# Edge matmuls of the last two units by halves, an identity matmul that joins relu(node) + x in PSUM, and partial sums added on the way out of PSUM

## The chip, the cores and the metric

One Trainium2 chip, eight cores, one launch. Each core works by itself on its own 1024 of the 8192 nodes; the cores exchange nothing. The metric is the device time of the slowest core, in microseconds.

## The reference

```
pos = (adj > 0);  neg = (adj < 0)                         # 8192 x 8192, x is 8192 x 128, fp32
node = concat([pos @ x, neg @ x]) @ node_weight + node_bias
edge = (adj @ x) @ edge_weight + edge_bias
out  = layernorm(x + relu(node) + edge)                   # over the 128 features, eps 1e-5
```

The adjacency of these inputs has no negative entry, so `neg @ x` is zero. The kernel finds that out at run time and leaves out a second pass.

## The kernel before, in words

A core's 1024 rows are two blocks (`b` = 0, 1) of 512 columns of the transposed adjacency. Each block is 16 units (`u`) of four tiles of 128 x 512; the 32 units come in a fixed `order`, and `g` counts them. The last two, `g` = 30 and 31 (`ALL - 2`, `ALL - 1`), are units of the last block, `LAST`.

For every unit SP loads `raw` (1 MB). ACT rounds it to `adj_hi` (fp32r) and, off the way, sums relu(-adj) to look for negatives. VectorE makes `mask` (adj > 0) and `adj_lo` = raw - adj_hi. TensorE accumulates in PSUM, per tile, two matmuls of 512 columns for the mask (`times_mask`: x_hi and x_lo times mask, into `mask_ps[b]`) and three for the edge (`times_adj`: x_hi times adj_hi, x_hi times adj_lo, x_lo times adj_hi, into `edge_ps[b]`). `x_hi`, `x_lo` are the halves of x. When a block is summed, its sums are copied to SBUF and multiplied by the weights (`project`: four 128-column blocks, each fp32 and recorded as two matmuls).

The order on each engine is written out by hand, with semaphores between engines. Each engine takes its own instructions in that order. At the end, before the change:

- TensorE: mask of units 30 and 31; edge of unit 30, all 512 columns; the total of the negatives; `project_node(LAST)`; then the edge of unit 31 by halves of 256 columns: the first half into `edge_ps[LAST]`; half of the second into another bank, `rest_ps`; `project_edge(LAST)` of all four blocks (the second two of them then lack unit 31, which `rest_ps` holds); the remainder of the second half; `project_rest`.
- ACT: `evict_edge(LAST)`, all 512 columns; `evict_rest` (256 columns of `rest_ps`); the square roots of both halves.
- VectorE: copy of the mask sums; flag; `add_node` (bias, then relu and x, into `summed`); `add_edge` of 512 columns; moments of the first half; `add_rest` of 256 columns; moments of the second half; normalise of the first half, of the second half.
- SP: a store of each half when it is normalised.

A branch for adjacencies with negatives follows. It isn't taken here.

Of the kernel before, what the change touches and what calls it, by code (L numbers as in the profile page):

```python
# [51 lines left out]
def adj_resnorm(nc, adj, x, w_node, b_node, w_edge, b_edge, out):  # L52
# [42 lines left out]
    with ExitStack() as stack:  # L95
# [6 lines left out]
        def semaphore(name):  # L102
            return stack.enter_context(nc.semaphore(name))
# [17 lines left out]
        rest_support = sbuf("rest_support", [P, COLS], F32)  # L121
        w_pos_sb = sbuf("w_pos_sb", [P, F], F32)
# [40 lines left out]
        first_half_done = semaphore("first_half_done")  # L163
        edge_evicted = semaphore("edge_evicted")
        rest_evicted = semaphore("rest_evicted")
        node_projected = semaphore("node_projected")
        edge_projected = semaphore("edge_projected")
        rest_projected = semaphore("rest_projected")
# [5 lines left out]
        rest_added = semaphore("rest_added")  # L174
# [124 lines left out]
        @block.gpsimd  # L299
        def _(pool):  # L300
            pool.memset(eps_sb[:], EPS).then_inc(constants_set, 1)
            pool.memset(ones[:], 1.0).then_inc(constants_set, 1)

        @block.scalar
        def _(act):
# [21 lines left out]

            def evict_rest():
                span = slice(HALF * P, COLS)
                act.activation(rest_support[:, span], rest_ps[:, span], ACT.Copy).then_inc(rest_evicted, 1)  # L330
# [29 lines left out]
            act.wait_ge(first_half_done, 1)  # L360
            evict_edge(LAST)
            act.wait_ge(split_used, through(ALL - 1))
            evict_rest()
# [10 lines left out]
        def _(dve):  # L374
# [47 lines left out]
            def add_edge(b):  # L422
                dve.tensor_tensor(summed[:], summed[:], edge_out_ps[b][:], ALU.add).then_inc(edge_added, 1)

            def add_rest():
                half = slice(HALF, SUBS)
                dve.tensor_tensor(summed[:, half], summed[:, half], rest_out_ps[:, half], ALU.add).then_inc(rest_added, 1)

            def mean_and_var(s0, s1):
                for s in range(s0, s1):  # L430
                    dve.bn_stats(stats[:, s], summed[:, s])
# [6 lines left out]
            def normalise(s0, s1, nth):  # L438
                dve.wait_ge(std_ready, nth)
                dve.reciprocal(rstd[:, s0:s1], std[:, s0:s1]).then_inc(rstd_ready, 1)  # L440
                dve.wait_ge(rstd_ready, nth)
                if nth > 1:

                    dve.wait_ge(stored, 16 * (1 if nth <= len(rounds) else nth - 1))
                for s in range(s0, s1):
                    last = dve.tensor_scalar(normed[:, s], summed[:, s], mean_var[:, s, 0:1], rstd[:, s:s + 1],  # L446
                                             ALU.subtract, ALU.mult)
                last.then_inc(normed_ready, 1)
# [51 lines left out]
            with dve.If(dve.value_load(none_negative[0:1, 0:1]) == 0):  # L500
                for k in range(ALL):
                    g = ALL + k
                    b = k // UNITS
                    dve.wait_ge(raw_loaded[g % RAW_RING], arrivals(g))

                    dve.wait_ge(mask_used, through(g - MASK_RING))
                    dve.tensor_scalar(mask[:, g % MASK_RING], raw[:, g % RAW_RING], 0.0, None,
                                      ALU.is_lt).then_inc(mask_ready, 1)
                    if k % UNITS == UNITS - 1:

                        dve.wait_ge(mask_used, through(g))
                        dve.tensor_copy(mask_support[:], neg_ps[:]).then_inc(mask_evicted, 1)
                        add_node(b, BLOCKS + b + 1)
                        dve.wait_ge(node_added, BLOCKS + b + 1)
                        add_edge(b)
                        dve.wait_ge(edge_added, BLOCKS + b + 1)
                        if b == LAST:
                            add_rest()
                            dve.wait_ge(rest_added, 2)
                        mean_and_var(0, SUBS)  # L520
                        normalise(0, SUBS, len(rounds) + b + 1)

        @block.tensor
        def _(pe):
# [19 lines left out]
            def project(into, support, weights, s0=0, s1=SUBS):  # L544

                for s in range(s0, s1):
                    mm = pe.matmul(into[:, s], support[:, s * P:(s + 1) * P], weights[:], start=True, stop=True)  # L547
                return mm
# [5 lines left out]
            def project_edge(b):  # L554
                pe.wait_ge(edge_evicted, b + 1)
                project(edge_out_ps[b], edge_support, w_edge_sb).then_inc(edge_projected, 1)
# [9 lines left out]
            for g in range(ALL):  # L566
                b, u = order[g]
                for i, (t0, t1) in enumerate(pieces(g)):
                    pe.wait_ge(x_lo_ready, x_needed(g, t1 - 1))
                    if g < ALL - 1:  # L570
                        pe.wait_ge(mask_ready, piece(g, i))
                        times_mask(mask_ps[b], mask[:, g % MASK_RING], u, t0, t1)
                    if g == ALL - 2:

                        pe.wait_ge(mask_ready, through(ALL - 1))
                        times_mask(mask_ps[LAST], mask[:, (ALL - 1) % MASK_RING], UNITS - 1, 0, TILES)
                    pe.wait_ge(lo_ready, piece(g, i))
                    if g < ALL - 1:
                        times_adj(edge_ps[b], g, t0, t1, first=(u, t0) == (0, 0),
                                  last=(b, u, t1) == (0, UNITS - 1, TILES)).then_inc(split_used, 1)  # L580
                if g == FIRST_DONE + PROJECT_AT:
                    pe.wait_ge(weights_loaded, 5 * 16)
                    project_node(0)
                    project_edge(0)
# [14 lines left out]
            with pe.If(pe.value_load(none_negative[0:1, 0:1]) == 0):  # L599
                for k in range(ALL):  # L600
# [6 lines left out]
                    times_mask(neg_ps, mask[:, g % MASK_RING], u, 0, TILES)  # L607
                    if u == UNITS - 1:
# [40 lines left out]
```

## Time and profile before

| | |
|---|---|
| median of 3 runs | 175.1 us (174.23 to 175.29) |
| span of the profiled execution (core 3, the slowest) | 172.2 us; no device time of its own is recorded beside it |
| spans of all cores | 168.1 to 172.2 us |
| TensorE matmul busy | 158.1 us, 92% of the span |
| VectorE, ACT busy | 132.9 and 132.8 us, 77% each |
| HBM read | 38.08 MB, 224 GB/s over the span |

Times in the views below are microseconds from the first instruction of core 3. PE is TensorE, PEld its weight loads, DVE is VectorE, ACT ScalarE, SP the queue that issues the DMAs. A row of the timeline is start, duration, engine, line, operation, and what it writes and reads.

### The profile page before, as it was taken

To read this page: it belongs to the slowest core of one execution; us is meant where nothing else is said; L and a number is where in the kernel's file an instruction comes from. 1 tells how busy PE (TensorE), PEld (TensorE's weight loads), DVE (VectorE), ACT (ScalarE), POOL (GpSimd) and SP (SyncE) were. 2 spreads that over 40 slices of the span, in tenths; PEclk is the share of its full clock that TensorE was granted. 3 is DMA by queue.
4 is the path that set the end of the run, shared out by engine and by line. 5 is a ranking of instruction groups with operands and counts; after the bars stand their busy time and mean duration, and the time that the engine had idled before them with its cause. 6 is when DMAs were issued, how large, how long until landed. Compare 5 with 4: busy or idle time off the path is not lost.

```text
span 172.2 us, 1893 instructions; the slowest of 8 cores (168.1 to 172.2 us)
## 1 busy us (share of the span) xinstructions
PE 158.1 (92%) x698; PEld 127.5 (74%) x698; DVE 132.9 (77%) x128; ACT 132.8 (77%) x121; POOL 0.3 (0%) x6
## 2 busy tenths in 40 slices
PE   7198999993999999999999999999999999999970
PEld 2075888872777888888888888888888888888860
DVE  1095998824699968999998999899779979983344
ACT  4155979915699959999989999999998189996020
POOL 0000000000000000000000000000000000000000
PEclk9969999999699999999999999999999999999995
DMA  4799997399846999798989977868778633400002
GB/s 68 195 349 306 323 359 163 42 264 335 280 200 229 277 335 312 246 335 306 324 257 321 321 274 259 266 257 257 244 259 270 249 145 118 190 0 0 0 0 70
DMA packets 8219, 38.75 MB, mean 225 GB/s; under 512 B 912, under 2 KB 2064, under 8 KB 4752
## 3 DMA queue, kind: packets, MB, share of 16 engines
q1 hardware_dynamic: 8208, 38.60, 69.3%
q8 instruction: 7, 0.11, 0.3%
q14 instruction: 4, 0.03, 0.1%
HBM read 38.08 MB, written 0.52 MB: 224 GB/s over the span
## 4 chain that ended last, share of the span: by engine, by line
PE 73%; DMA 15%; SPq 5%; issue 2%; DVE 2%; ACT 1%; DVEq 0%
DMA raw<-adj 15%; PE mask_ps L528 14%; PE mask_ps L529 14%; PE edge_ps L539 14%; PE edge_ps L540 14%; PE edge_ps L541 14%; SPq L256 4%; PE edge_out_ps L547 1%; PE node_out_ps L547 1%; DVE mask L387 1%; SPq L235 1%; ACT relu_out L314 0%; PE mask_ps L547 0%; DVE normed L446 0%; SPq L240 0%
## 5 line engine op out<-in xcount | busy, mean ns | idle before, releaser
L394 DVE TENSOR_TENSOR adj_lo<-raw,adj_hi 128x2048 fp32r<-128x2048 f32 (+2 forms) x39 | 74.3, 1906 | 8.5 <-ACT adj_hi L323 7.8
L323 ACT ACTIVATE adj_hi<-raw 128x2048 fp32r<-128x2048 f32 (+2 forms) x39 | 62.4, 1604 | 20.9 <-DMA raw<-adj 19.3
L314 ACT ACTIVATE relu_out<-raw 128x2048 bf16<-128x2048 f32 x32 | 60.6, 1895 | 0.0
L528 PE MATMUL mask_ps<-mask,x_hi 128*128 128x512 f32 x128 | 51.4, 401 | 7.2 <-DVE mask L387 7.2
L387 DVE TENSOR_SCALAR mask<-raw 128x2048 fp32r<-128x2048 f32 (+2 forms) x39 | 40.2, 1030 | 17.2 <-DMA raw<-adj 13.9
L539 PE MATMUL edge_ps<-adj_hi,x_hi 128*128 128x512 f32 (+1 forms) x132 | 51.5, 390 | 0.4 <-DVE adj_lo L394 0.4
L540 PE MATMUL edge_ps<-adj_lo,x_hi 128*128 128x512 f32 (+1 forms) x132 | 51.0, 386 | 0.0
L529 PE MATMUL mask_ps<-mask,x_lo 128*128 128x512 f32 x128 | 51.0, 398 | 0.0
L541 PE MATMUL edge_ps<-adj_hi,x_lo 128*128 128x512 f32 (+1 forms) x132 | 50.8, 385 | 0.0
L528 PEld LDWEIGHTS mask_ps<-mask,x_hi 128*128 128x128 f32 x128 | 24.6, 192 | 13.9 <-issue 8.9
L539 PEld LDWEIGHTS edge_ps<-adj_hi,x_hi 128*128 128x128 f32 x132 | 25.1, 191 | 6.8 <-DVE adj_lo L394 2.0
L541 PEld LDWEIGHTS edge_ps<-adj_hi,x_lo 128*128 128x128 f32 x132 | 25.1, 190 | 5.0
L540 PEld LDWEIGHTS edge_ps<-adj_lo,x_hi 128*128 128x128 f32 x132 | 25.1, 190 | 4.7
L529 PEld LDWEIGHTS mask_ps<-mask,x_lo 128*128 128x128 f32 x128 | 24.8, 193 | 5.0
L379 DVE TENSOR_TENSOR x_lo<-x_stage,x_hi 128x1024 fp32r<-128x1024 f32 x7 | 8.5, 1218 | 0.0
L308 ACT ACTIVATE x_hi<-x_stage 128x1024 fp32r<-128x1024 f32 x7 | 7.3, 1042 | 0.0
L314 ACT ACTIVATION_READ_ACCUMULATOR relu_out<-raw 128x1 f32 x32 | 6.0, 188 | 0.0
L334 ACT ACTIVATE std<-mean_var,eps_sb 128x2 f32<-128x2 f32 (+1 forms) x3 | 0.9, 296 | 6.3 <-DVE mean_var L435 6.3
L326 ACT ACTIVATE edge_support<-edge_ps 128x512 f32<-128x512 f32 x2 | 1.2, 588 | 5.9 <-PE edge_ps L541 5.9
L565 PE MATMUL mask_ps<-warm 128*128 128x512 bf16 x8 | 3.6, 631 | 1.2 <-DVE warm L450 1.2
L565 PEld LDWEIGHTS mask_ps<-warm 128*128 128x128 bf16 x8 | 1.0, 142 | 2.8 <-issue 1.6
L379 DVE TENSOR_TENSOR x_lo<-x_own,x_hi 128x128 fp32r<-128x128 f32 (+2 forms) x3 | 1.5, 510 | 2.0 <-ACT x_hi L308 2.0
(32 smaller groups left out, 27.1 us busy)
## 6 DMA issues: line engine op xcount, KB each, us to landing
raw<-adj SPq DMA_DIRECT2D x27, 1024.0 KB, 6.7
raw<-adj SPq DMA_DIRECT2D x8, 512.0 KB, 11.5
x_stage<-x SPq DMA_DIRECT2D x7, 512.0 KB, 9.5
raw<-adj SPq DMA_DIRECT2D x4, 256.0 KB, 7.2
x_own<-x SPq DMA_DIRECT2D x1, 256.0 KB, 5.9
out<-normed SPq DMA_DIRECT2D x1, 256.0 KB, 2.0
out<-normed SPq DMA_DIRECT2D x2, 128.0 KB, 1.8
x_own<-x SPq DMA_DIRECT2D x1, 192.0 KB, 6.9
```

Of the source, the lines that this page charges most:

```text
L256: sp.dma_start(raw[:, g, cols(t0, t1)], adj[b, u, :, cols(t0, t1)]).then_inc(head_loaded[piece(g, i) - 1], 16)
L308: act.activation(x_hi[:, slice(*x_pieces[n])], x_raw(n), ACT.Copy).then_inc(x_hi_ready, 1)
L314: act.activation(relu_out[:, g % 2], raw[:, g % RAW_RING], ACT.Relu, scale=NEG_SCALE, accum_out=neg_sums[:, g:g + 1]).then_inc(negatives_a ...
L323: act.activation(adj_hi[:, g % SPLIT_RING, span], raw[:, g % RAW_RING, span], ACT.Copy).then_inc(hi_ready, 1)
L379: dve.tensor_tensor(x_lo[:, span], x_raw(n), x_hi[:, span].bitcast(F32), ALU.subtract).then_inc(x_lo_ready, 1)
L387: dve.tensor_scalar(mask[:, g % MASK_RING, span], raw[:, g % RAW_RING, span], 0.0, None, ALU.is_gt).then_inc(mask_ready, 1)
L394: dve.tensor_tensor(adj_lo[:, g % SPLIT_RING, span], raw[:, g % RAW_RING, span], adj_hi[:, g % SPLIT_RING, span].bitcast(F32), ALU.subtrac ...
L528: pe.matmul(into[:], x_tile(x_hi, u, t), mask_unit[:, cols(t, t + 1)], start=first, stop=False)
L529: mm = pe.matmul(into[:], x_tile(x_lo, u, t), mask_unit[:, cols(t, t + 1)], start=False, stop=last)
L539: pe.matmul(into[:, rows], x_tile(x_hi, u, t), hi, start=first and t == t0, stop=False)
L540: pe.matmul(into[:, rows], x_tile(x_hi, u, t), lo, start=False, stop=False)
L541: mm = pe.matmul(into[:, rows], x_tile(x_lo, u, t), hi, start=False, stop=last and t == t1 - 1)
```

## The change

On TensorE both last units are now done by halves: the first halves of units 30 and 31 go into `edge_ps[LAST]`, then the second halves of both into `rest_ps`. Between them lies the projection of the first half alone (two blocks). So `edge_ps[LAST]` holds the first half complete, and its second half without units 30 and 31.

ACT still evicts all 512 columns of `edge_ps[LAST]`. The second half of the evicted sums isn't projected by itself: VectorE adds it to `rest_ps` on the way out of PSUM, into `rest_support`. ACT's `evict_rest` is gone.

The add of node and edge for the second half moves to TensorE: an identity matmul (fp32, 256 columns) puts `summed` (relu(node) + x) into the bank `rest_out_ps`, and the last projection accumulates onto it. VectorE's `add_rest` is gone, and the moments and the normalise of the second half read that bank of PSUM instead of `summed` in SBUF. `add_edge` is now of the first half, 256 columns. VectorE's order at the end is now: first half added, its moments, its normalise; then the eviction and add of the rest; then moments and normalise of the second half.

POOL builds the identity at the start (a memset and an affine_select of 128 x 128).

```diff
         def _(pool):
             pool.memset(eps_sb[:], EPS).then_inc(constants_set, 1)
             pool.memset(ones[:], 1.0).then_inc(constants_set, 1)
+            pool.memset(identity[:], 0.0).then_inc(identity_cleared, 1)
+            pool.wait_ge(identity_cleared, 1)
+            pool.affine_select(identity[:], identity[:], pattern=[[-1, P]], compare_op=ALU.not_equal, fill=1.0,
+                               base=0, channel_multiplier=1).then_inc(identity_set, 1)
...
-            act.wait_ge(first_half_done, 1)
+            act.wait_ge(half_done, 1)
             evict_edge(LAST)
-            act.wait_ge(split_used, through(ALL - 1))
-            evict_rest()
             for n in range(1, len(rounds)):
                 sqrt_var(*rounds[n][1:], n + 1)
...
             dve.wait_ge(node_added, BLOCKS)
-            dve.wait_ge(edge_projected, BLOCKS)
-            add_edge(LAST)
-            dve.wait_ge(edge_added, BLOCKS)
+            dve.wait_ge(edge_projected, 2)
+            add_edge(LAST, 0, HALF)
+            dve.wait_ge(edge_added, 2)
             mean_and_var(0, HALF)
-            dve.wait_ge(rest_projected, 1)
-            add_rest()
-            dve.wait_ge(rest_added, 1)
-            mean_and_var(HALF, SUBS)
             normalise(0, HALF, 2)
-            normalise(HALF, SUBS, 3)
+
+            dve.wait_ge(half_done, 2)
+            dve.wait_ge(edge_evicted, 2)
+            span = slice(HALF * P, COLS)
+            dve.tensor_tensor(rest_support[:, span], rest_ps[:, span], edge_support[:, span], ALU.add).then_inc(
+                rest_evicted, 1)
+            dve.wait_ge(edge_projected, 3)
+            mean_and_var(HALF, SUBS, rest_out_ps)
+            normalise(HALF, SUBS, 3, rest_out_ps)
...
+            def project_edge(nth):
+                b, s0, s1 = rounds[nth - 1]
+                pe.wait_ge(edge_evicted, nth)
+                project(edge_out_ps[b], edge_support, w_edge_sb, s0, s1).then_inc(edge_projected, 1)

             def project_rest():
                 pe.wait_ge(rest_evicted, 1)
-                project(rest_out_ps, rest_support, w_edge_sb, HALF, SUBS).then_inc(rest_projected, 1)
+                project(rest_out_ps, rest_support, w_edge_sb, HALF, SUBS, onto_sum=True).then_inc(edge_projected, 1)
...
+            for g in (ALL - 2, ALL - 1):
+                pe.wait_ge(mask_ready, through(g))
+                times_mask(mask_ps[LAST], mask[:, g % MASK_RING], order[g][1], 0, TILES)
+            pe.wait_ge(lo_ready, through(ALL - 2))
+            times_adj(edge_ps[LAST], ALL - 2, 0, TILES, 0, HALF)
             pe.wait_ge(constants_set, 2)
             pe.wait_ge(summed_up, 1)
             pe.matmul(total_ps, neg_total[:], ones[:], start=True, stop=True).then_inc(total_ready, 1)
             project_node(LAST)
-
-            MID = TILES // 2
-            times_adj(edge_ps[LAST], ALL - 1, 0, TILES, 0, HALF, last=True).then_inc(first_half_done, 1)
-            times_adj(rest_ps, ALL - 1, 0, MID, HALF, SUBS, first=True)
-            project_edge(LAST)
-            times_adj(rest_ps, ALL - 1, MID, TILES, HALF, SUBS, last=True).then_inc(split_used, 1)
+            pe.wait_ge(lo_ready, through(ALL - 1))
+            times_adj(edge_ps[LAST], ALL - 1, 0, TILES, 0, HALF, last=True).then_inc(half_done, 1)
+            times_adj(rest_ps, ALL - 2, 0, TILES, HALF, SUBS, first=True)
+            project_edge(2)
+            times_adj(rest_ps, ALL - 1, 0, TILES, HALF, SUBS, last=True).then_inc(half_done, 1)
+
+            pe.wait_ge(identity_set, 1)
+            pe.wait_ge(node_added, BLOCKS)
+            pe.matmul(rest_out_ps[:, HALF:SUBS], identity[:], summed[:, HALF:SUBS], start=True, stop=False,
+                      skip_group_check=True).then_inc(sum_joined, 1)
             project_rest()
```

In `project`, `onto_sum` leaves out the start of a new sum, so that the blocks accumulate. The branch that isn't taken has edits too.

## Rows read from the trace of the kernel before

**Rows 1.** Span and mean granted clock of the slowest core.
```profile
core 3: 172.2 us, clock 0.970
```

**Rows 2.** Stretches of core 3: length, busy time of PE, PEld, DVE, ACT, POOL, clock, DMA.
```profile
60.00:120.00 60.00, 60.00 (x267) 49.67 (x266) 55.31 (x36) 57.33 (x49) 0.00 (x0) 1.00 0.88 292
...
158.00:172.20 14.20, 8.85 (x59) 7.46 (x58) 6.13 (x20) 1.57 (x4) 0.00 (x0) 0.88 0.07 21
```

**Rows 3.** The chain that ended last, near its end: start, length, what.
```profile
166.17 0.39 ACT rest_support L330
...
166.61 0.72 PE mask_ps L547 x4
...
167.36 0.43 DVE summed L427
...
167.81 0.29 DVE stats L431
...
168.37 0.25 DVE mean_var L435 x2
```

**Rows 4.** Timeline of TensorE from the edge of unit 30 on.
```profile
158.05 0.39 PE L539 MATMUL edge_ps<-adj_hi,x_hi 128*128 128x512 f32 x1
...
160.54 0.39 PE L541 MATMUL edge_ps<-adj_hi,x_lo 128*128 128x512 f32 x1
...
160.98 1.16 PE L547 MATMUL node_out_ps<-w_pos_sb,mask_support 128*128 128x128 f32 x8
161.90 0.36 PE L539 MATMUL edge_ps<-adj_hi,x_hi 128*128 128x256 f32 x1
162.10 0.28 PE L540 MATMUL edge_ps<-adj_lo,x_hi 128*128 128x256 f32 x1
...
163.29 0.28 PE L541 MATMUL edge_ps<-adj_hi,x_lo 128*128 128x256 f32 x1
...
164.26 1.16 PE L547 MATMUL edge_out_ps<-w_edge_sb,edge_support 128*128 128x128 f32 x8
165.18 0.36 PE L539 MATMUL edge_ps<-adj_hi,x_hi 128*128 128x256 f32 x1
...
165.85 0.28 PE L541 MATMUL edge_ps<-adj_hi,x_lo 128*128 128x256 f32 x1
```

**Rows 5.** Timeline of ACT: the eviction of `edge_ps[LAST]` and the last root.
```profile
163.61 0.60 ACT L326 ACTIVATE edge_support<-edge_ps 128x512 f32<-128x512 f32 x1 [5.86 <-PE edge_ps L541]
...
168.66 0.30 ACT L334 ACTIVATE std<-mean_var,eps_sb 128x2 f32<-128x2 f32 x1 [1.26 <-DVE mean_var L435]
```

**Rows 6.** Timeline of VectorE in the tail.
```profile
158.25 0.69 DVE L482 COPY mask_support<-mask_ps 128x512 f32<-128x512 f32 x1 [0.28 <-PE mask_ps L529]
...
165.53 0.69 DVE L423 TENSOR_TENSOR summed<-summed,edge_out_ps 128x512 f32<-128x512 f32 x1 [1.93 <-PE edge_out_ps L547]
...
168.54 0.13 DVE L440 RECIPROCAL rstd<-std 128x2 f32<-128x2 f32 x1
168.71 0.60 DVE L446 TENSOR_SCALAR normed<-summed,mean_var,rstd 128x128 f32<-128x128 f32 x2
169.22 0.16 DVE L440 RECIPROCAL rstd<-std 128x2 f32<-128x2 f32 x1
169.42 0.60 DVE L446 TENSOR_SCALAR normed<-summed,mean_var,rstd 128x128 f32<-128x128 f32 x2
```

**Rows 7.** Groups of VectorE by line and shape: busy time, mean ns, idle before.
```profile
L387 DVE TENSOR_SCALAR mask<-raw 128x512 fp32r<-128x512 f32 x4 | 1.7, 420 | 4.7 <-DMA raw<-adj 4.7
...
L420 DVE SCALAR_TENSOR_TENSOR summed<-summed,x_own 128x512 f32<-128x512 f32 x2 | 1.4, 692 | 0.1
```

**Rows 8.** The stretch in which the clock left 1.00 after the last matmul (columns as rows 2).
```profile
168.60:169.00 0.40, 0.00 (x0) 0.00 (x0) 0.36 (x4) 0.30 (x1) 0.00 (x0) 0.57 0.00 0
```

**Rows 9.** Timeline of TensorE at the lower clock, behind a pause for data.
```profile
43.23 0.63 PE L528 MATMUL mask_ps<-mask,x_hi 128*128 128x512 f32 x1
43.66 0.63 PE L529 MATMUL mask_ps<-mask,x_lo 128*128 128x512 f32 x1
```

More of the change, by code:

```diff
@@ L121, in adj_resnorm @@
         rest_support = sbuf("rest_support", [P, COLS], F32)
+        identity = sbuf("identity", [P, P], F32)
         w_pos_sb = sbuf("w_pos_sb", [P, F], F32)
@@ L162, in adj_resnorm @@
         mask_evicted = semaphore("mask_evicted")
-        first_half_done = semaphore("first_half_done")
+        half_done = semaphore("half_done")
+        identity_cleared = semaphore("identity_cleared")
+        identity_set = semaphore("identity_set")
         edge_evicted = semaphore("edge_evicted")
-        rest_evicted = semaphore("rest_evicted")
         node_projected = semaphore("node_projected")
         edge_projected = semaphore("edge_projected")
-        rest_projected = semaphore("rest_projected")
+        sum_joined = semaphore("sum_joined")
+        rest_evicted = semaphore("rest_evicted")
         x_biased = semaphore("x_biased")
@@ L173, in adj_resnorm @@
         edge_added = semaphore("edge_added")
-        rest_added = semaphore("rest_added")
         moments_ready = semaphore("moments_ready")
@@ L326, in evict_edge @@
                 act.activation(edge_support[:], edge_ps[b][:], ACT.Copy).then_inc(edge_evicted, 1)
-            def evict_rest():
-                span = slice(HALF * P, COLS)
-                act.activation(rest_support[:, span], rest_ps[:, span], ACT.Copy).then_inc(rest_evicted, 1)
             def sqrt_var(s0, s1, nth):
@@ L420, in add_node, with add_edge, mean_and_var @@
                 dve.scalar_tensor_tensor(summed[:], summed[:], 0.0, rows, ALU.max, ALU.add).then_inc(node_added, 1)
[L422 to L429, printed above, removed]
+            def add_edge(b, s0=0, s1=SUBS):
+                dve.tensor_tensor(summed[:, s0:s1], summed[:, s0:s1], edge_out_ps[b][:, s0:s1], ALU.add).then_inc(
+                    edge_added, 1)
+            def mean_and_var(s0, s1, rows=summed):
                 for s in range(s0, s1):
-                    dve.bn_stats(stats[:, s], summed[:, s])
+                    dve.bn_stats(stats[:, s], rows[:, s])
                 dve.drain()
@@ L436, in mean_and_var, with normalise @@
                 last.then_inc(moments_ready, 1)
-            def normalise(s0, s1, nth):
+            def normalise(s0, s1, nth, rows=summed):
                 dve.wait_ge(std_ready, nth)
@@ L445, in normalise @@
                 for s in range(s0, s1):
-                    last = dve.tensor_scalar(normed[:, s], summed[:, s], mean_var[:, s, 0:1], rstd[:, s:s + 1],
+                    last = dve.tensor_scalar(normed[:, s], rows[:, s], mean_var[:, s, 0:1], rstd[:, s:s + 1],
                                              ALU.subtract, ALU.mult)
@@ L514, in _ @@
                         dve.wait_ge(node_added, BLOCKS + b + 1)
+                        if b == LAST:
+                            dve.wait_ge(edge_projected, 4)
                         add_edge(b)
                         dve.wait_ge(edge_added, BLOCKS + b + 1)
-                        if b == LAST:
-                            add_rest()
-                            dve.wait_ge(rest_added, 2)
                         mean_and_var(0, SUBS)
@@ L542, in times_adj, with project @@
                 return mm
-            def project(into, support, weights, s0=0, s1=SUBS):
+            def project(into, support, weights, s0=0, s1=SUBS, onto_sum=False):
                 for s in range(s0, s1):
-                    mm = pe.matmul(into[:, s], support[:, s * P:(s + 1) * P], weights[:], start=True, stop=True)
+                    mm = pe.matmul(into[:, s], support[:, s * P:(s + 1) * P], weights[:], start=not onto_sum,
+                                   stop=not onto_sum or s == s1 - 1, skip_group_check=onto_sum)
                 return mm
@@ L565, in _ @@
                 pe.matmul(mask_ps[LAST][:], warm[:, 0:P], warm[:], start=True, stop=True)
-            for g in range(ALL):
+            for g in range(ALL - 2):
                 b, u = order[g]
@@ L569, in _ @@
                     pe.wait_ge(x_lo_ready, x_needed(g, t1 - 1))
[L570 to L576, printed above, removed]
+                    pe.wait_ge(mask_ready, piece(g, i))
+                    times_mask(mask_ps[b], mask[:, g % MASK_RING], u, t0, t1)
                     pe.wait_ge(lo_ready, piece(g, i))
-                    if g < ALL - 1:
-                        times_adj(edge_ps[b], g, t0, t1, first=(u, t0) == (0, 0),
-                                  last=(b, u, t1) == (0, UNITS - 1, TILES)).then_inc(split_used, 1)
+                    times_adj(edge_ps[b], g, t0, t1, first=(u, t0) == (0, 0),
+                              last=(b, u, t1) == (0, UNITS - 1, TILES)).then_inc(split_used, 1)
                 if g == FIRST_DONE + PROJECT_AT:
@@ L583, in _ @@
                     project_node(0)
-                    project_edge(0)
+                    project_edge(1)
+            for g in (ALL - 2, ALL - 1):
[3 more added lines that the diff above has]
+            times_adj(edge_ps[LAST], ALL - 2, 0, TILES, 0, HALF)
             pe.wait_ge(constants_set, 2)
@@ L607, in _ @@
                     times_mask(neg_ps, mask[:, g % MASK_RING], u, 0, TILES)
+                    if (b, u) == (LAST, 0):
+                        pe.wait_ge(normed_ready, len(rounds))
+                        project(edge_out_ps[LAST], rest_support, w_edge_sb, HALF, SUBS).then_inc(edge_projected, 1)
                     if u == UNITS - 1:
```

3 lines of the change are left out of this document (removed).

## The prediction

> **What bounds the kernel now.** I read the spans first: core 3 ends last and is the core shown [rows 1]. Then the stretches: between 60 and 120 us TensorE is busy without a gap, while the stretch from 158.00 to the end has 8.85 us of matmuls in 14.20 us [rows 2]. So the body is paced by TensorE, the change leaves it alone, and only the tail can move. In the end of the chain [rows 3] the reader is to see a relay with one engine at a time: ACT evicts the last partial sum (166.17), TensorE projects it (166.61), VectorE adds it (167.36), takes the moments (167.81, 168.37), ACT takes the root and VectorE normalises. The last normalise starts at 169.42 and takes 0.60 [rows 6], so it ends at 170.02; the store and the end of the program make up the other 2.2 us to 172.2.
>
> The sum is made on that end, 170.02. The profiled execution has a span of 172.2 and no device time of its own; the median of the three runs, 175.1, lies 2.9 above the span, and I keep that 2.9 and the 2.2 behind the last normalise constant.
>
> **TensorE up to the last edge matmul.** Prices from [rows 4]: matmuls of 512 columns start 0.226 apart (158.05 to 160.54, eleven steps), those of 256 columns 0.119 apart (162.10 to 163.29, ten steps), so two halves cost 0.012 more than a whole. A projection block of four 128-column blocks holds the stream for 0.92 (160.98 to 161.90, and 164.26 to 165.18), and the matmul behind a block takes one step of 0.20 instead of 0.119.
> - Unit 30, first half: 12 x 0.119 = 1.43 from 158.05, so to 159.48. The total and its wait keep their 0.21 (160.77 to 160.98), so the node projection starts at 159.69. Its cover: the copy of the mask sums ends at 158.25 + 0.69 = 158.94 [rows 6], still 0.75 earlier; without that cover the stream would wait for it.
> - Unit 31, first half: from 159.69 + 0.92 = 160.61; its last matmul starts at 160.61 + 0.20 + 10 x 0.119 = 162.00. ACT started 0.32 behind that matmul before (163.29 to 163.61) and takes 0.60 [rows 5]: the eviction runs from 162.32 to 162.92.
> - Unit 30, second half: 12 x 0.119 from 162.12, to 163.55. The edge projection, now two 128-column blocks, waits for the eviction, which is 0.6 early. Before, the halves ahead of it ended at 164.13 (163.29 + 7 x 0.119) and it started at 164.26, since the eviction ended at 164.21; this small wait goes. Start 163.60; it holds the stream 0.46.
> - Unit 31, second half: from 164.06; last matmul at 164.06 + 0.20 + 10 x 0.119 = 165.45, against 165.85 before. That is the gain of the reordering: 0.40, from +0.14 for halves, -0.46 for the shorter projection and about -0.1 for the wait. With the same 0.32 behind it, the sum over both units can be taken out of PSUM from 165.77.
>
> **VectorE, and who is queued behind whom.** Here lies the catch. The eviction of the second half moves from ACT, which stood idle for it, to VectorE, whose program puts it behind `normalise(0, HALF, 2)`. So the wait for half_done is reached only when the first half is wholly done; queued behind it are the eviction and all moments and normalising of the second half, and TensorE's last projection waits for it.
> - The first half's results are there at 163.60 + 0.75 to 0.81 (0.75 from 166.61 to 167.36 in [rows 3] for two blocks; 1.27 for four up to 165.53 [rows 6], less 0.46), so the add starts at 164.38.
> - From there by the steps of before: +0.45 stats, +0.56 aggregation [rows 3], +0.29 root (168.37 to 168.66) [rows 5], +0.30 for the root and 0.04 for the hand-over (as from 167.33 to 167.36), +0.17 from reciprocal to normalise, +0.51 until the next instruction may start (168.54, 168.71, 169.22) [rows 6]: 2.32. VectorE is free at 166.70, which is 0.93 after the sums are ready.
> - Eviction and add of 256 columns: priced by the add of before, 0.43 [rows 3], then 0.05 to TensorE (ACT's end at 166.56 to 166.61): the last projection starts at 167.18. Before: 166.61. It is later, though its input is earlier.
> - What was removed behind it: the add of the rest, 0.45. Projection to stats 0.75, so stats at 167.93, against 167.81.
> - Then +0.56, +0.29, +0.34, +0.20 (169.22 to 169.42), +0.60 [rows 6]: 169.92. The normalise of the first half no longer stands between root and reciprocal, which saves about 0.22.
>
> **Edits whose price the trace doesn't show.** The second half is read from PSUM by four instructions that read SBUF before. A single-source compare of 512 columns from SBUF takes 0.420 [rows 7], a copy of 512 out of PSUM 0.69 [rows 6]: 0.27 more, or 0.07 for each 128-column normalise, 0.13 for the two. I take that price, with nothing as its lower end: 169.92 + 0.13 = 170.05. For the two bn_stats I have no row from PSUM; an operation with two sources costs 0.692 from SBUF alone [rows 7] and 0.69 with PSUM [rows 6], so I take nothing, with 0.13 (the same drop) as the other end; those equal rows exclude a gain. The Trainium skill weighs against this edit more strongly: "VectorE: DVE Perf Modes", section "The TRN2 errata", gives a VectorE instruction a fixed 58 cycles from SBUF and 120 from PSUM. By that the four would cost 0.26 more between them and the end would be an estimated 170.2; the equal rows of the two-source adds speak against a fixed surcharge, so the sum leaves it out.
>
> The identity matmul moves 256 fp32 columns as the last projection's two blocks do, so its own cost is at most the 0.72 of that row [rows 3]; on the path it may cost nothing. It waits for the node add, which ends at 159.69 + 1.2 for the projection + 2 x 0.69 + 0.08, about 162.3, 3 us early. It fills TensorE from 165.57 to 166.3 at the latest, while VectorE is still on the first half until 166.70. I cost it at nothing; without that cover it would cost up to 0.72. Building the identity on POOL is two instructions in the first microseconds that nothing needs before 165; nothing. The stores keep their queue on SP; the first one is issued some 2.5 us earlier and alone, which helps nobody, as the second alone sets the end.
>
> **Sum.** 170.05 against 170.02: +0.03. With the ends above (-0.13 for the normalise, +0.13 for bn_stats, 0.03 either way for the first add) it is -0.13 to +0.19. The change gains 0.40 on TensorE, 0.45 for the add and 0.22 for the normalise, and gives back 0.93 of VectorE's queue and some 0.1 in PSUM reads. Span 172.2, time 175.1.
>
> **Rivals.**
> *Faster: VectorE isn't in the way.* If the first half were done by 165.77, the eviction would start then, the last projection at 166.3 (behind the identity matmul), and the end would be 166.3 + 0.75 + 1.99 + 0.13 = 169.17: 0.85 earlier, 174.2. It needs 2.32 us of steps to shrink to 1.4, or the first projection to be ready 0.93 earlier; part of that gives part of the gain. For it: relays can overlap more closely than the rows add up. Against: every step is measured, with its hand-over.
> *Slower: TensorE's clock falls in the new pause.* Between the identity matmul (over at 166.3, perhaps at 166.0) and the last projection (167.18) TensorE idles for about a microsecond, where it had 0.47 before. After the last matmul of before (167.33) this core's granted clock left 1.00 about 1.3 us later: the slice from 168.60 shows 0.57 [rows 8], on its way from the level of 2.4 GHz to that of 1.2. At the lower level the matmuls of 512 start 0.43 apart [rows 9], 1.9 times 0.226; the projection's 0.72 would be 1.37 at most, so 0.65 longer: 175.1 + 0.65 = 175.7 or 175.8. It decides only if the fall comes before 167.2, that is within the pause; on the trace the fall came a little later than this pause is long.
> *The reordering gains nothing.* If each change of accumulator among the halves cost the 0.20 step of a matmul behind a block instead of 0.119, the first projection and all behind it would come up to 0.2 later: 175.3, just at the upper end of the forecast's bounds, and it is counted there.
>
> **How the numbers follow.** Forecast 0.78 (175.1; by the bounds 175.0 to 175.3), faster rival 0.08 (174.2), slower rival 0.12 (175.7), anything else 0.02. The three runs lay from 174.23 to 175.29. The range reaches a little below the faster rival, as the lowest run lay 0.9 under the median, and to the slower rival with 0.2 for the highest run: 174.0 to 175.9. About 1% is what a measurement of this kernel can tell from no change, 1.75 us; no case above reaches it, so 0.92 for within 1%, and 0.04 on each side for what I don't see.
>
> **What would show it.** Right: the eviction of the rest on VectorE starts directly behind the first half's normalise, near 166.7, about 0.9 behind the last edge matmul's result; the last edge matmul starts 0.4 earlier relative to the start of unit 30's edge work; the last projection starts about 0.6 later than before. Normalise from PSUM longer than the first half's by 0.07 each; bn_stats equal. Wrong: VectorE waits for half_done (then the faster rival), a granted clock under 1.00 between 166 and 168 (the slower one), or a body that differs before 158 us, which the sum takes as equal.

## The result, and the profile after

The changed kernel takes 176.2 us (median of 20 runs) against 175.0 us for the kernel before (20 runs). The ratio is 1.0066 with a 95% interval of 1.0039 to 1.0093. No change was forecast: the kernel is 0.7% slower, and its time lies outside the range. The ratios leave out executions in which one die ran some per cent longer at a lower granted clock; the traces below of the eviction first, and of both edits together, are of such executions, but their tail's computation is the same on all eight cores to 0.01 us.

The computation itself came out no longer. The time is lost behind its last instruction, in the store.

Span of the slowest core, against [rows 1]:

```profile
core 4: 174.7 us, clock 0.977
```

The body before unit 30's edge work is unchanged code, and it varies by some microseconds from core to core and run to run. So I count from the first edge matmul of unit 30, as the prediction did (158.05 in [rows 4]). In the timeline of TensorE of the changed kernel that is 159.62:

```profile
159.62 0.28 PE L539 MATMUL edge_ps<-adj_hi,x_hi 128*128 128x256 f32 x1
...
165.13 0.60 PE L547 MATMUL edge_out_ps<-w_edge_sb,edge_support 128*128 128x128 f32 x4
165.50 0.36 PE L539 MATMUL edge_ps<-adj_hi,x_hi 128*128 128x256 f32 x1
...
166.89 0.28 PE L541 MATMUL edge_ps<-adj_hi,x_lo 128*128 128x256 f32 x1
167.01 0.59 PE L599 MATMUL mask_ps<-summed,identity 128*128 128x256 f32 x2
168.66 0.71 PE L547 MATMUL mask_ps<-w_edge_sb,rest_support 128*128 128x128 f32 x4 [1.06 <-DVE rest_support L493]
```

The last edge matmul starts 7.27 us behind that zero (before: 7.80). The identity matmul takes 0.59 us, then TensorE waits 1.06 us for VectorE. The last projection starts at 9.04 (before: 8.56).

Timeline of VectorE, against [rows 6]:

```profile
165.85 0.42 DVE L423 TENSOR_TENSOR summed<-summed,edge_out_ps 128x256 f32<-128x256 f32 x1 [1.97 <-PE edge_out_ps L547]
...
167.68 0.60 DVE L443 TENSOR_SCALAR normed<-summed,mean_var,rstd 128x128 f32<-128x128 f32 x2
168.19 0.42 DVE L493 TENSOR_TENSOR rest_support<-edge_ps,edge_support 128x256 f32<-128x256 f32 x1
169.41 0.49 DVE L428 BATCH_NORM_STATS2 stats<-mask_ps 128x6 f32<-128x128 f32 x2 [0.80 <-PE mask_ps L547]
...
170.79 0.73 DVE L443 TENSOR_SCALAR normed<-mask_ps,mean_var,rstd 128x128 f32<-128x128 f32 x2
```

The eviction (168.19) starts right behind the normalise of the first half. The last normalise, now from PSUM, takes 0.73 us and ends at 171.52, which is 11.90 behind the zero. Before it was 11.97. So the computation ends 0.07 us earlier, and yet the span ends 174.7 - 171.52 = 3.2 us behind it, against 172.2 - 170.02 = 2.1 to 2.2. Over the eight cores this end is 2.87 to 3.22 us (mean 3.02), before 2.13 to 2.26 (mean 2.18). This 0.84 us is the loss in the tail.

What SP waits for in the end is the landing of that store. The same row of the waits of SP's queue, of the kernel before:

```profile
SPq L296 <- DMA out<-normed: 0.8, 1, 0.8
```

and of the changed kernel:

```profile
SPq L298 <- DMA out<-normed: 1.8, 1, 1.8
```

The DMA views of short stretches say why. Queue 1 is the data; queues 8 and 14, kind "instruction", are code. Of the changed kernel, first from 172.3 to 172.9 us, then from 173.3 to 173.9:

```profile
DMA packets 136, 0.13 MB, mean 219 GB/s; under 512 B 15, under 2 KB 135, under 8 KB 135
...
q1 hardware_dynamic: 135, 0.12, 60.7%
q14 instruction: 1, 0.01, 8.1%
...
DMA packets 10, 0.02 MB, mean 41 GB/s; under 512 B 1, under 2 KB 9, under 8 KB 9
...
q8 instruction: 1, 0.02, 10.5%
q1 hardware_dynamic: 9, 0.01, 6.7%
```

The store is 128 packets of 1 KB and 16 small ones. 135 packets run in the first stretch, and beside them one packet of code of 8 KB. The other nine run 0.5 us and more later. The code packet starts at 172.55 and takes 0.78 us, and the first of the eight late data packets starts at 173.33, when it ends. Eight of 128 is the share of one of the 16 DMA engines. On all eight cores eight packets are late, and the first of them starts within 0.02 us of the code packet's end. The kernel before, from 170.8 to 171.4 us and from 171.4 to 172.1:

```profile
q1 hardware_dynamic: 142, 0.13, 64.6%
...
q8 instruction: 1, 0.02, 15.6%
q14 instruction: 1, 0.01, 9.3%
q1 hardware_dynamic: 2, 0.00, 0.1%
```

There the store's data are through, and only then comes the code. The order of the two differs, and so does the distance of the two stores: 3.25 us instead of 0.71. The experiments set these two against each other.

VectorE's branch stands beside the end of its last normalise. The row of the kernel before, whose normalise ends at 170.02, and of the changed kernel, where it ends at 171.52:

```profile
L500 DVEq COMPARE_BRANCH  x1: 67/67/67, 170.0 to 170.0; - x1
```

```profile
L501 DVEq COMPARE_BRANCH  x1: 67/67/67, 171.4 to 171.4; - x1
```

### The profile page after: what moved, and what is told of

The parts are those of the page before. It is cut to its first block, busy times and chain, and to the rows that moved or that the text cites. A ratio compares the mean times of both kernels' runs of the same rounds, so it can differ in the third digit from the quotient of the medians.

```text
span 174.7 us, 1917 instructions; the slowest of 8 cores (170.2 to 174.7 us)
## 1 busy us (share of the span) xinstructions
PE 158.9 (91%) x708; PEld 128.6 (74%) x708; DVE 132.9 (76%) x128; ACT 132.8 (76%) x120; POOL 0.8 (0%) x8
## 4 chain that ended last, share of the span: by engine, by line
PE 70%; DMA 15%; SPq 7%; DVE 3%; issue 2%; ACT 1%; DVEq 0%; ACTq 0%
DMA raw<-adj 15%; PE mask_ps L528 14%; PE mask_ps L529 14%; PE edge_ps L539 13%; PE edge_ps L541 13%; PE edge_ps L540 13%; SPq L258 5%; PE node_out_ps L547 1%; PE edge_out_ps L547 1%; SPq L237 1%; DVE mask L387 1%; ACT x_hi L314 1%; DVE normed L443 1%; PE mask_ps L547 0%; SPq L242 0%
## 5 line engine op out<-in xcount | busy, mean ns | idle before, releaser
L539 PE MATMUL edge_ps<-adj_hi,x_hi 128*128 128x512 f32 (+1 forms) x136 | 52.2, 384 | 0.5 <-DVE adj_lo L394 0.4
L541 PE MATMUL edge_ps<-adj_hi,x_lo 128*128 128x512 f32 (+1 forms) x136 | 51.7, 380 | 0.0
L540 PE MATMUL edge_ps<-adj_lo,x_hi 128*128 128x512 f32 (+1 forms) x136 | 51.7, 380 | 0.0
L539 PEld LDWEIGHTS edge_ps<-adj_hi,x_hi 128*128 128x128 f32 x136 | 26.0, 191 | 6.5 <-DVE adj_lo L394 1.7
L540 PEld LDWEIGHTS edge_ps<-adj_lo,x_hi 128*128 128x128 f32 x136 | 25.9, 191 | 4.7
L541 PEld LDWEIGHTS edge_ps<-adj_hi,x_lo 128*128 128x128 f32 x136 | 25.9, 190 | 4.8
```

The costliest lines, as they stand in the source:

```text
L539: pe.matmul(into[:, rows], x_tile(x_hi, u, t), hi, start=first and t == t0, stop=False)
L540: pe.matmul(into[:, rows], x_tile(x_hi, u, t), lo, start=False, stop=False)
L541: mm = pe.matmul(into[:, rows], x_tile(x_lo, u, t), hi, start=False, stop=last and t == t1 - 1)
```

## The experiments

Two theories. **Collision**: VectorE's branch behind the last normalise (the `If` that the inputs don't take) makes its sequencer (the part of the engine that reads its program) fetch code by DMA; this fetch runs on the DMA engines that carry the store, and in the changed kernel one engine serves it first. The branch doesn't wait for the normalise to end, only for it to be issued, while the store waits for its end. So a normalise that takes 0.13 us longer, since it reads PSUM, moves the store behind the fetch. **Lone store**: the last store is slow because it follows the first by 3.25 us instead of 0.71.

In the table, "computation" runs from unit 30's first edge matmul to the end of the last normalise, "end" from there to the end of the span (mean of eight cores, and the extremes); all are of one profiled execution each. "Ratio" is that of the device times.

| kernel | computation | end | sum | ratio to before (95%) |
|---|---|---|---|---|
| before | 11.97 | 2.18 (2.13 to 2.26) | 14.15 | 1 |
| changed | 11.90 | 3.02 (2.87 to 3.22) | 14.93 | 1.0066 (1.0039 to 1.0093) |
| changed, late branch | 11.90 | 2.27 (2.11 to 2.59) | 14.17 | 0.9989 (0.9953 to 1.0025) |
| before, rest read from PSUM | 12.11 | 3.76 (3.07 to 4.62) | 15.87 | 1.0027 (0.9993 to 1.0061) |
| changed, eviction first | 10.92 | 3.04 (2.86 to 3.39) | 13.97 | 0.9971 (0.9930 to 1.0011) |
| changed, eviction first, late branch | 10.92 | 2.14 (2.12 to 2.26) | 13.07 | 0.983 (0.976 to 0.990), again 0.988 (0.983 to 0.992) |
| before, late branch | 11.96 | 2.13 (2.11 to 2.17) | 14.09 | 0.9982 (0.9947 to 1.0017) |
| changed, early load | 11.94 | 2.44 (2.30 to 2.58) | 14.39 | 0.9995 (0.9965 to 1.0025) |
| eviction first, no identity | 11.24 | 3.09 (2.88 to 3.34) | 14.33 | 1.0026 (0.9993 to 1.0058) |
| the same, one instruction less | 11.24 | 2.27 (2.12 to 2.47) | 13.51 | 0.9958 (0.9922 to 0.9993) |
| before, two instructions more | 11.96 | 3.34 (3.14 to 3.93) | 15.31 | 1.0011 (0.9974 to 1.0048) |

The repetition of the version with both edits has 10.92, 2.19 (2.12 to 2.31) and 13.11.

The sums carry the argument. The ratios also hold the spread of the body, which is larger than most of these steps, and each goes by the slowest core alone. Two of them are below what their sums would give: for "rest read from PSUM", +1.72 us would be 1.010, and for "two instructions more", +1.16 us would be 1.007; both lie above the intervals. The runs also list the span of every core. The mean over the eight cores, over the same runs as the ratio, differs from that of the kernel before by +1.66 us (95% interval 0.4 either way) and +0.89 (0.4) in these two, and by -0.72 (0.5) in "one instruction less", whose sum is -0.64. So the differences in the tail are those of the runs, not of one execution; why the slowest core shows less of the first two is open.

**Late branch.** In the changed kernel:

```diff
+            dve.wait_ge(normed_ready, len(rounds))
             dve.wait_ge(flag_ready, 1)
             with dve.If(dve.value_load(none_negative[0:1, 0:1]) == 0):
```

> The changed kernel, in which VectorE waits for its own last normalise before it loads the flag and branches. Collision theory (an 8 KB code fetch, asked for by VectorE's branch and starting 1.16 us behind it, is served by one DMA engine ahead of that engine's eight packets of the last store, which then come 0.7 to 1.2 us late): the branch moves about 0.7 us later, the fetch starts behind the store's data, all 128 packets of the last store lie within 0.6 us, from the end of the last normalise to the end of the span 2.2 to 2.3 us instead of 3.2; ratio to before 0.998 to 1.002 where the change alone gave 1.0066. Lone-store theory (the second store is slow because 3.2 us instead of 0.7 lie between the two stores): nothing changes, 3.2 us, ratio 1.006.

The branch moves from 0.14 us ahead of the normalise's end to 0.99 behind it, the fetch comes at 1.62 to 1.92 instead of 1.01 to 1.19, and the store's data lie in one piece again. The normalise, the branch and SP's wait, in the slowest core:

```profile
168.94 0.73 DVE L443 TENSOR_SCALAR normed<-mask_ps,mean_var,rstd 128x128 f32<-128x128 f32 x2
```

```profile
L502 DVEq COMPARE_BRANCH  x1: 72/72/72, 170.7 to 170.7; - x1
```

```profile
SPq L298 <- DMA out<-normed: 1.0, 1, 1.0
```

The stores are still 3.25 us apart, so the lone-store theory fails. (In the four cores with an end over 2.3, TensorE's last step ahead of the common end, at 2.08 us and later, came last, in two of them together with SP's.) The size is the forecast one, and the ratio is 1 within its interval.

**One part of the change alone: reading from PSUM.** The kernel before, with the rest's sum in PSUM:

```diff
+            joined_ps = mask_ps[0][:].rearrange("p (s f) -> p s f", f=F)
+
+            def join_rest():
+                half = slice(HALF, SUBS)
+                dve.tensor_tensor(joined_ps[:, half], summed[:, half], rest_out_ps[:, half], ALU.add).then_inc(rest_added, 1)
...
-            add_rest()
+            join_rest()
             dve.wait_ge(rest_added, 1)
-            mean_and_var(HALF, SUBS)
+            mean_and_var(HALF, SUBS, joined_ps)
             normalise(0, HALF, 2)
-            normalise(HALF, SUBS, 3)
+            normalise(HALF, SUBS, 3, joined_ps)
```

> The kernel before with one part of the change alone: the sum of the rest is written to PSUM by the same add, and the moments and the normalise of the second half read it there. Collision theory: the normalise takes 0.13 us longer, the branch stays where it was, so the store's descriptors come 0.13 us later against the fetch; the fetch goes ahead of one engine's packets as in the changed kernel; end of the last normalise to end of span 3.1 to 3.2 us instead of 2.2, ratio 1.005 to 1.008 (+0.13 and +0.8 to 1.0 us). Lone-store theory: the stores stay 0.7 us apart, so the end stays at 2.2 us behind the normalise, and the ratio is 1.001.

The 0.13 us in the normalise brings an end of 3.07 to 4.62 us, with the stores 0.84 us apart. In the slowest core:

```profile
core 4: 173.8 us, clock 0.990
```

```profile
168.45 0.73 DVE L452 TENSOR_SCALAR normed<-mask_ps,mean_var,rstd 128x128 f32<-128x128 f32 x2
```

```profile
SPq L296 <- DMA out<-normed: 3.2, 1, 3.2
```

The normalise ends at 169.18, the span 4.6 us later. In the four cores with an end over 4 sixteen packets are late, the shares of two engines: there the 16 KB packet of queue 8 starts 0.98 to 1.19 us behind the normalise as well. On the other four it starts at 1.34 or later, and eight packets are late. I read queue 8 as TensorE's code: in the body of the kernel before its packets come every 22 to 29 us, with some 180 to 270 recorded instructions of TensorE between them, while no other engine has more than 188 in the whole span. The tail is longer than expected (an end of 3.1 to 3.2), the ratio (1.0027) smaller than expected (1.005 to 1.008, which its interval reaches).

**Eviction first.** The changed kernel, with VectorE's order changed:

```diff
-            normalise(0, HALF, 2)
-
             dve.wait_ge(half_done, 2)
             dve.wait_ge(edge_evicted, 2)
...
                 rest_evicted, 1)
+            normalise(0, HALF, 2)
             dve.wait_ge(edge_projected, 3)
```

> The changed kernel with the eviction of the rest ahead of the normalise of the first half on VectorE. By the prediction's reading (VectorE's queue holds the eviction up 0.9 us): the last projection starts 0.9 to 1.0 us earlier and the last normalise ends as much earlier. Collision theory: the last normalise still reads PSUM, so the end stays 3.2 us behind it: ratio about 1.001. Lone-store theory: the stores come closer together (about 2 us or less), so the end comes nearer to 2.2 us behind it, ratio 0.996 to 0.999. If the hold were no cost: ratio unchanged at 1.0066.

VectorE's timeline, where the eviction now starts as soon as the sums are ready (7.59 us behind the zero, 0.32 behind the start of the last edge matmul) and the normalise fills the time of the projection:

```profile
167.40 0.25 DVE L432 BATCH_NORM_AGGREGATE mean_var<-stats 128x2 f32<-128x6 f32 x2
167.75 0.42 DVE L491 TENSOR_TENSOR rest_support<-edge_ps,edge_support 128x256 f32<-128x256 f32 x1
168.09 0.16 DVE L437 RECIPROCAL rstd<-std 128x2 f32<-128x2 f32 x1
168.28 0.60 DVE L443 TENSOR_SCALAR normed<-summed,mean_var,rstd 128x128 f32<-128x128 f32 x2
168.97 0.50 DVE L428 BATCH_NORM_STATS2 stats<-mask_ps 128x6 f32<-128x128 f32 x2
```

The computation ends 0.98 us earlier (10.92), the size of the hold that the prediction named (0.93). The end stays at 3.04 us, with the stores 2.20 us apart, as the collision theory has it. The ratio alone wouldn't decide: its 0.9971 lies where the lone-store theory put it, and its interval reaches the 1.001 of the other.

**Both edits.** Eviction first and the late branch.

> Both edits: eviction of the rest first, and VectorE's branch behind its last normalise. Collision theory with the hold of the prediction: 0.9 to 1.0 us from the hold and 0.9 to 1.0 from the store; span and time 1.8 to 2.0 us under the changed kernel, ratio 0.994 to 0.997, so faster than both. Lone-store theory: as the run with the eviction first alone.

> The fastest version again, since its first comparison (0.983) is further from 1 than its trace accounts for: the last normalise ends 1.05 us earlier than before and the end of the span lies 2.1 us behind it, 1.1 us in all, which is a ratio of 0.994. A ratio of 0.992 to 0.996 would say that the rest of the first one came from the body's spread; 0.985 or less, that the tail isn't all.

The tail is 1.08 us shorter than before, as expected, which is a ratio of 0.994. Both comparisons came out lower (0.983 and 0.988), from three and four runs, and both intervals end under 0.994. The second lies between the two answers that its expectation set apart. In the mean span of the cores the second is 1.91 us shorter (0.5 either way), so the excess isn't the slowest core's alone. What is beyond the tail's 1.1 us isn't explained by anything in the traces. That this version beats the kernel before, and with it the slower changed one, is shown; how much more than the tail's 0.6% it gains is open.

**The late branch in the kernel before.** The same line added there.

> The kernel before with the late branch alone. Collision theory: the fetch was behind the last store's data already, so nothing is won: 2.1 to 2.3 us from the last normalise's end to the end of the span, ratio 0.998 to 1.002. If the late branch gained by anything other than the order of fetch and store, it would gain here too: ratio 0.994.

End 2.13, ratio 1 within its interval. The late branch wins nothing where the fetch was behind the store already.

**Early load.** The changed kernel, the flag loaded ahead of the last normalise:

```diff
+            dve.wait_ge(flag_ready, 1)
+            flag = dve.value_load(none_negative[0:1, 0:1])
             normalise(HALF, SUBS, 3, rest_out_ps)
...
-            dve.wait_ge(flag_ready, 1)
-            with dve.If(dve.value_load(none_negative[0:1, 0:1]) == 0):
+            with dve.If(flag == 0):
```

> The changed kernel with the flag loaded ahead of the last normalise, so that VectorE branches as soon as the normalise is issued, some 0.5 us earlier. Collision theory: the fetch follows the branch by 1.15 to 1.2 us, so it starts about 0.5 us behind the normalise's end and is over at about 1.2, as the store's data begin: one engine's share comes 0.2 to 0.4 us late instead of 0.7 to 1.0, and the span ends 2.3 to 2.5 us behind the normalise; ratio 1.001 to 1.004. If the fetch isn't VectorE's, it doesn't move with the branch and the end stays at 3.0.

The branch moves 0.57 us ahead, to 0.71 before the normalise's end, and the fetch to 0.44 to 0.75 behind it: it follows. The end is 2.30 to 2.58 us: the store's last packet is through 1.46 to 1.75 us behind the normalise, in the changed kernel 2.04 to 2.37. The ratio (0.9995) came out under the expected 1.001 to 1.004, but its interval reaches 1.0025. So the fetch is VectorE's, and what it costs depends on how much of it falls on the store.

**Eviction first, no identity.** VectorE adds the rest into SBUF, as before the change:

```diff
-            pe.matmul(rest_out_ps[:, HALF:SUBS], identity[:], summed[:, HALF:SUBS], start=True, stop=False,
-                      skip_group_check=True).then_inc(sum_joined, 1)
...
             dve.wait_ge(edge_projected, 3)
-            mean_and_var(HALF, SUBS, rest_out_ps)
-            normalise(HALF, SUBS, 3, rest_out_ps)
+            half = slice(HALF, SUBS)
+            dve.tensor_tensor(summed[:, half], summed[:, half], rest_out_ps[:, half], ALU.add).then_inc(sum_joined, 1)
+            dve.wait_ge(sum_joined, 1)
+            mean_and_var(HALF, SUBS)
+            normalise(HALF, SUBS, 3)
...
-                project(rest_out_ps, rest_support, w_edge_sb, HALF, SUBS, onto_sum=True).then_inc(edge_projected, 1)
+                project(rest_out_ps, rest_support, w_edge_sb, HALF, SUBS).then_inc(edge_projected, 1)
```

> The eviction of the rest first, and no identity matmul: VectorE adds the rest into SBUF as in the kernel before, and the second half's moments and normalise read SBUF. By the prediction's prices the add costs 0.45 us and reading SBUF gives 0.13 back: the last normalise ends 0.32 us later than with the eviction first (11.24 instead of 10.92 us behind the start of unit 30's edge). Collision theory: as the normalise takes 0.60 again and the branch stands by its end, the store goes ahead of the fetch without a late branch: span ends 2.2 us behind the normalise, together 0.7 us under the kernel before: ratio 0.994 to 0.998.

The computation came out to the hundredth (11.24), the end didn't: 3.09 instead of 2.2. Here the collision theory missed, as I had put it. In this trace the branch stands 0.40 us behind the end of the flag's load, where it is 0.03 in the kernels before and after the change; and on six cores the fetch starts 0.64 to 0.69 us behind the branch, not 1.16 (on the other two 1.06 and 1.12). VectorE had 187 recorded instructions ahead of the branch, as in the runs of the changed kernel with the late branch, which show the same 0.40; the kernel before had 185, the changed one 186. That suggested that the piece of code that VectorE holds ends between load and branch, so that the fetch is asked for there, earlier. No row shows the asking itself.

**The place in the code, both ways.** First two idle instructions more in the kernel before, at 1 us:

```diff
             dve.memset(warm[:], 0.0).then_inc(warm_set, 1)
+            dve.memset(normed[:, 0, 0:1], 0.0)
+            dve.memset(normed[:, 1, 0:1], 0.0)
```

> The kernel before with two idle instructions more on VectorE at 1 us (two memsets of one column), 170 us ahead of the end. Where the eviction-first kernel without the identity missed, VectorE had 187 recorded instructions ahead of its branch, the branch came 0.4 us late and the fetch 1.05 us behind the flag load; the kernel before has 185. Refined collision theory: the fetch follows VectorE's step into its next piece of code, by the branch or, if the piece ends between load and branch, already behind the load. So with 187 the fetch starts about 1.0 us behind the last normalise's end, one engine's packets of the last store wait for it, and the span ends 2.9 to 3.3 us behind the normalise instead of 2.2, with everything up to there as before: ratio 1.003 to 1.007. If the place in the code doesn't matter: 2.2 us, ratio 1.000.

The tile's instructions and landings in core 0, and its wait:

```profile
L451 DVE MEMSET normed<- x1: 59/59/59, 1.1 to 1.1; 128x1 f32 x1
L452 DVE MEMSET normed<- x1: 59/59/59, 1.1 to 1.1; 128x1 f32 x1
...
DMA to landing us min/median/max: 1.7/2.0/2.7
```

```profile
SPq L296 <- DMA out<-normed: 1.8, 1, 1.8
```

The computation is the same to 0.01 us; the end is 3.14 to 3.93, with the fetch at 1.0 to 1.54 behind the normalise. In the kernel before it is recorded at 1.32 to 1.55, and nothing waits for it. So the recorded start of a packet of code doesn't tell which of the two was first in line; that eight packets of the store begin when it ends does. Two instructions of 59 ns, 170 us ahead of the end and hidden under the first loads, cost 1.16 us of tail. The ratio (1.0011, at most 1.0048) doesn't show all of it; the mean span of the cores does (+0.89 us, 0.4 either way). Then one instruction less in the version without the identity (POOL clears `warm`):

```diff
+            pool.memset(warm[:], 0.0).then_inc(warm_set, 1)
             pool.memset(eps_sb[:], EPS).then_inc(constants_set, 1)
...
-            dve.memset(warm[:], 0.0).then_inc(warm_set, 1)
```

> The eviction first without the identity, with one instruction less on VectorE: POOL clears the tile for the warm-up matmuls instead. Refined collision theory: 186 recorded instructions ahead of the branch, so that the branch comes 0.04 us behind the flag load again and the fetch 1.16 us behind the branch, after the store's descriptors: span ends 2.2 us behind the normalise instead of 2.9 to 3.3, normalise at 11.24 us as it was; tail 0.7 us shorter than before, ratio 0.994 to 0.998. If the place in the code doesn't matter: 2.9 to 3.3 us, ratio 1.0026 as without it.

The wait in its slowest core, against 2.0 in the slowest core of the version it is made from:

```profile
SPq L298 <- DMA out<-normed: 0.7, 1, 0.7
```

The branch is 0.03 us behind the load again and the end is 2.12 to 2.47 us: the place in the code decides in both directions, as the refined theory said. Why it does (a piece of code that ends there) is argued from the 0.40 us, not shown.

## Why the prediction was wrong

The step that failed is the one that the sum stood on: "I keep that 2.9 and the 2.2 behind the last normalise constant", and with it, of the stores, "the second alone sets the end". The second store does set the end, but its 2.2 us contained a race that I didn't see: the code fetch of VectorE's branch, one DMA engine and some tenths of a microsecond. It became 2.9 to 3.2. No case of the forecast had a slower end from there; the slower one that I gave (the clock) isn't what happened. The profile before had the rows: "q14 instruction" in the table of DMA queues, and the branch at the end of VectorE's program. The 2.9 was no property of the kernel either: in each of the 20 runs of the changed kernel the device time is 1.73 to 1.90 us above the longest span of its cores, and the rest of the 2.9 is the difference between two executions. As it stood on both sides, it didn't move the forecast.

The steps ahead of it, against the trace:
- TensorE's reordering: last edge matmul 0.40 earlier by the sum, 0.53 measured (7.27 against 7.80). The matmul behind the node projection cost its 0.20 step, but the shorter projection held the stream for 0.37 (165.13 to 165.50), not 0.46, and had nothing to wait for.
- The first half's add: 6.33 us behind the zero by the sum, 6.23 measured.
- VectorE's queue: hold 0.93 forecast. Measured: eviction at 168.19, where the sums were ready at 166.89 + 0.32 = 167.21, so 0.98; and 0.98 came back in the run with the eviction first.
- Normalise from PSUM: 0.13 more for two, 0.73 against 0.60, as forecast. The two bn_stats: 0.49 from either. The Trainium skill, "VectorE: DVE Perf Modes", section "The TRN2 errata", has a higher fixed cost for each read of PSUM, by which the prediction had 0.26 us for the four. Measured are 0.13: bn_stats and the adds show no surcharge, and the 0.065 of each normalise is of that size, but rows of one width can't tell a fixed cost from one that grows with the columns.
- The identity matmul: 0.59 us, inside the hold, so nothing on the path. Without it, 0.32 us more (11.24 against 10.92), which is the add (0.45) less the PSUM reads (0.13), again as priced.
- The clock stayed at 1.00 in the pause of TensorE (windows of core 4 of the changed kernel):

```profile
167.60:168.60 1.00, 0.00 (x0) 0.00 (x0) 0.96 (x4) 0.00 (x0) 0.00 (x0) 1.00 0.00 0
```

- Sum: end of the last normalise 12.00 forecast, 11.90 measured.

So the 0.13 us that were priced at 0.13 us cost 0.84 more, where they moved a transfer behind another one. The one recorded VectorE instruction that the changed kernel has more than the kernel before (186 against 185) isn't it: the version with one instruction less has 186 as well and ends 2.27 behind its normalise. The tail explains +0.78 us (14.93 against 14.15); the measured ratio is +1.15 us with an interval of 0.7 to 1.6.

## What to carry to other kernels

A constant behind the last instruction is a chain as well: list what else is on the DMA queues there, code included, and in what order it is asked for. Put a branch that follows the last computation behind the completion of that computation, so that its fetch can't get between the result and its store. Putting it ahead helps as well: 0.57 us earlier gave back 0.58 of the 0.84 us; further ahead wasn't run. Before moving work onto an engine that stood idle for nothing, look at what its queue already holds at that moment: the eviction, moved from ACT to VectorE and put behind a normalise there, waited 0.98 us, and moving it ahead of that normalise gave it back.

## What the runs showed of the hardware

- An engine's code arrives in packets (8 KB in queue 14 here, 16 KB in queue 8), and they hold up data: such a packet took 0.3 to 2.1 us in the tails, and one sixteenth of a store's packets began when it ended, on all eight cores of the changed kernel. The Trainium skill, "Runtime: NRT & Kernel Launch", section "Instruction fetch mechanics", says that the sequencer fetches the next block of code through a DMA queue of its own, mostly hidden, and that a taken branch out of the held window forces a fetch before execution can continue. That code comes through other queues than the data agrees; whether queue 14 is VectorE's alone no run shows, and its packets are half the page's 16 KiB. The stall doesn't show: in the changed kernel VectorE's next recorded instruction comes 0.56 us behind the branch, and the packet starts 1.15 or more behind it. So the fetch was hidden for VectorE, and the store paid.
- From VectorE's branch to the start of that fetch: 1.15 to 1.18 us on seven cores of the changed kernel (1.32 on the eighth), and 1.15 to 1.19 on five (1.39 to 1.46 on three) with the branch 0.57 us earlier. With 187 recorded instructions ahead of it the branch came 0.40 us behind the flag's load, with 185 and 186 0.03, wherever the load stands right ahead of the branch.
- Two instructions on an engine, 170 us earlier, decided such a race: 185 recorded ones ahead of the branch gave an end of 2.18 us, 187 gave 3.34, with nothing else changed.
